# Key and query stacks of the first two head groups made by selection products instead of through DRAM, with the opening work dealt out anew

## The chip, the cores and the metric

The kernel runs on one core of one Trainium2 chip. The metric is the device time of one execution in microseconds (us). Each kernel is run several times, and the median is compared.

## The reference

It is a two-layer pre-norm decoder on x of shape (4, 512, 128), float32, with six residual sublayers, each on a layer norm of x. The change touches only the first, a latent causal attention with 16 heads of width 8 and a latent width of 32:

```python
k_eff = (W_dq.T @ W_uq.T @ W_uk).reshape(nh, hs, kvl)
v_eff = (W_uv.T @ W_o.T).reshape(kvl, nh, hs).transpose(1, 0, 2)
c_kv = x @ W_dkv.T
q = (x @ W_dq.T @ W_uq.T).reshape(B, T, nh, hs).transpose(0, 2, 1, 3)
q_lat = jnp.einsum('bhtd,hdl->bhtl', q, k_eff)
attn = jnp.einsum('bhtl,bsl->bhts', q_lat, c_kv) / math.sqrt(hs)
attn = jnp.where(causal_mask[None, None], -jnp.inf, attn)
attn = jax.nn.softmax(attn, axis=-1)
ctx = jnp.einsum('bhts,bsl->bhtl', attn, c_kv)
y = jnp.einsum('bhtl,hld->bhtd', ctx, v_eff).transpose(0, 2, 1, 3).reshape(B, T, C)
```

Behind it stand a cross-attention with gelu, a mixture feed-forward, a gated linear recurrence with its own inner feed-forward, a projection and an expert feed-forward with a last norm.

## The kernel before

The engines' instruction streams are written by hand, one block for each engine (`nc.Block`), and meet on semaphores (`S[...]`). No scheduler moves anything. What an engine issues stands in the order of its block, and a waiting instruction holds back all behind it on that engine.

**Folding the weights (line 1177).** PE multiplies the small weight matrices into three 128x128 matrices for queries, keys and values, in six products `fold(0)` to `fold(5)`. VectorE copies each result out of PSUM, in the order 0 to 5 (line 775), with two of the four normalised tiles `a_xn` behind the copies 1 and 3. Between the products PE runs `keep_warm`: a product of ones with ones whose result nobody reads. Each of the f32 products stands twice in the trace.

**Projecting.** For batch 0, `norm_piece` transposes the four normalised token tiles, ScalarE copies them to `a_xT`, and `k_piece`, `q_piece` and `v_piece` give keys, queries and values as heads by tokens. ScalarE rounds keys and queries to `qk_hi`, and VectorE takes the rest as `qk_lo`.

**Stacks.** Scores are computed at the reduced f32 format (fp32r), so a head's 8 rows of queries stand three times among each other (high, low, high) against high, high, low of the keys. Four heads are a group G: 16 groups in all (4 batches of 4), and for each a query stack `qm` of 96 rows and four key stacks `km`, one for each head, with zeros in the other heads' rows. Rows 96 to 99 are extra: in `km` a one in the head's own row (`key_rows`, line 527, on ScalarE), in `qm` the negated row maxima, by which the second score product comes out with the maximum subtracted. There are three stack buffers (`NSTACK`). The stacks of all groups but group 0 go through DRAM: SP writes `qk_hi` and `qk_lo` in six DMAs of 256 KB (line 266), waits for all of them (`scratch_written`), and reads a stack back in five DMAs (lines 294 and 298). A DMA issue keeps SP's queue for 0.3 to 0.6 us. The stack of group 0 is made without DRAM (`own_stack`, line 1308): PE multiplies `qk_hi` and `qk_lo` by selection matrices `own_sel`, ScalarE copies the query stack to `qm` twice (line 570), and VectorE the four key stacks with the other heads' rows set to zero (line 789).

**The attention loop.** A group's scores come in five units of 1024 columns. `s_unit(G, u)` multiplies queries by keys and adds the causal mask (lines 1233, 1238, 1244), VectorE takes the row maxima (`maxima`, lines 744 to 750), and after the fifth unit PE transposes them (`max_rows`, line 1261) and ScalarE puts them into `qm` (line 562). `t_unit(G, u)` computes the scores again, now as keys by queries (line 1253), ScalarE takes the exponential (line 587), GpSimd sets the entries above the diagonal to zero (line 388), and `values` multiplies by V (line 1276). Units of both kinds take three pairs of PSUM banks in turn (`score_units`), so a unit waits for the reader of the unit three places ahead of it. In PE's `group(b, g)` the `s_unit`s of group G+1 stand among the `t_unit`s of group G.

**Order around the change.** PE runs the `s_unit`s of group 0, then the group loop, which begins with `s_unit(1, 0)`. `keep_warm` writes bank 7. Behind the key copies VectorE runs five `maxima` of group 0, then of group 1 the first, the four `a_xn` tiles of batch 1 (line 727), and the other four. GpSimd runs the small steps of the norms (lines 367 and 370), `value_operand` (line 376), two memsets and then the causal selections.

Of the kernel before, what the change touches and what calls it, by code (L numbers as in the profile page):

```python
# [77 lines left out]
NSTACK = 3  # L78
NGROUPS = B * NG
# [22 lines left out]
def decoder_kernel(nc, x, ctxn, ctxT, attnw, selw, restw, rowsw, tw1, tw2, gb2row, out):  # L102
    es = ExitStack()
    with es:
# [48 lines left out]
        own_sel = sb("own_sel", [P, 4, SH], F32R, att)  # L153
# [60 lines left out]
        def bank(i, n=1):  # L214
            return ps[:, i, :] if n == 1 else ps[:, i:i + n, :]

        names = """x_loaded xs_loaded1 xs_loaded2 xs_loaded3 attnw_loaded restw_loaded ctx_loaded fold_psum fold_copied
            att_sum att_stats att_aggr att_var km_cleared0 km_cleared1 km_cleared2 km_ones qm_cleared vx_cleared neg_cleared sel_cleared own_head_set own_psum own_queries own_keys scratch_written act_const pool_const dve_const pool_step dve_step a_ln_var
# [18 lines left out]
        def stack_uses(G):  # L237

            return G // NSTACK + (G % NSTACK > 0)

# [17 lines left out]
        def _(sp):  # L258
# [54 lines left out]
            stack(1)  # L313
            stack(2)
# [29 lines left out]
        def _(pool):  # L344
# [101 lines left out]
            value_buffer()  # L446
            for G in range(NGROUPS):
# [59 lines left out]
        def _(act):  # L507
# [7 lines left out]
            clear(qm[:].rearrange("p n m (i t) -> p (n m i) t", i=NT), 2 * NSTACK * NT, S["qm_cleared"])  # L515
            act.wait_ge(S["attnw_loaded"], 16)
            act.wait_ge(S["sel_cleared"], 1)
            own = wa("ident")[:, 0:HG * HS].rearrange("p (j d) -> p j d", j=HG)
            for n, places in enumerate(OWN_PLACES):
                blocks = own_sel[:, n].rearrange("p (j pl d) -> p j pl d", j=HG, pl=3)  # L520
                for pl in places:
                    act.activation(blocks[:, :, pl, :], own, ACT.Copy).then_inc(S["act_const"], 1)
            act.activation(ident_b[:], wa("ident"), ACT.Copy).then_inc(S["act_const"], 1)
            for n in range(2):
                last = act.activation(mask_b[:, n, :], wa("mask"), ACT.Copy)
            last.then_inc(S["act_const"], 1)

            def key_rows(n):

                act.wait_ge(km_cleared[n], 1)  # L530
                for j in range(HG):
# [1136 lines left out]
```

## Time and profile before

| | us |
|---|---|
| median of 3 runs | 414.15 |
| the 3 runs | 408.52, 414.42, 414.15 |
| the profiled execution | 409.8 |
| its span in the profile | 408.1 |

The profile shows one execution. Its span is 1.7 us shorter than the time of the same execution; the rest lies around it. PE is busy for 93% of the span, VectorE for 70%, ScalarE for 56% and GpSimd for 33%, and the mean granted clock of PE is 0.975 of full.

A row of the timeline has start, duration, engine, line, operation and count, and in brackets how long the engine sat idle before it and who released it. A row of the chain of waits has start, duration and what ran. A row of a group by shape has the count, the busy time, the mean duration in ns of one, the idle time before them and its releaser. A row of the windows has for each engine the busy time and the number of instructions, and then the granted clock of PE (1.00 is full), the busy share of the DMA engines and their rate. PEld is PE's weight load.

### The profile page before, as it was taken

The numbers are of one execution on the slowest core, as the hardware profiler recorded it, in microseconds if no ns is written. First come the engines' busy times: TensorE is split into PE (matmuls) and PEld (weight loads), VectorE is DVE, ScalarE is ACT, GpSimd is POOL, SyncE is SP. The second block draws the span as 40 slices with busy tenths as digits, with TensorE's granted clock in tenths as the row PEclk, the third lists the DMA queues.
The fourth block names the chain that finished last, engine by engine and source line by source line (L and its number), as shares of the span: only waits on it lengthen the run. The fifth ranks groups of instructions, "written<-read, shape, count | busy, mean of one in ns | idle before, by whom it ended". The sixth has DMA issues, their size and how long they took to land.

```text
span 408.1 us, 6460 instructions
## 1 busy us (share of the span) xinstructions
PE 381.2 (93%) x2394; PEld 238.1 (58%) x2394; DVE 285.8 (70%) x774; ACT 228.9 (56%) x309; POOL 135.5 (33%) x260
## 2 busy tenths in 40 slices
PE   8969999999999999999997999999998798999992
PEld 6746666556666656655643557546644554758661
DVE  6577567666787677767748635447198979998576
ACT  7466555555666555555731531485789976133530
POOL 5102122424243322236613110402014232658861
PEclk9779999999999999999999999999999899999998
DMA  2350844445765921220000000000000000000003
GB/s 93 118 179 7 272 153 126 126 143 186 167 162 129 269 69 58 59 60 0 2 2 0 1 2 2 1 0 2 0 0 2 0 0 0 2 1 2 0 21 85
DMA packets 16792, 25.52 MB, mean 63 GB/s; under 512 B 2379, under 2 KB 6603, under 8 KB 16760
## 3 DMA queue, kind: packets, MB, share of 16 engines
q1 hardware_dynamic: 16760, 25.10, 21.4%
q8 instruction: 19, 0.31, 0.3%
q14 instruction: 13, 0.11, 0.1%
HBM read 17.76 MB, written 7.34 MB: 62 GB/s over the span
## 4 chain that ended last, share of the span: by engine, by line
PE 71%; DVE 15%; ACT 6%; issue 3%; DMA 2%; SPq 1%; POOL 1%; POOLq 0%; DVEq 0%
PE ps L1410 13%; PE ps L1233 10%; PE ps L1276 10%; PE ps L1253 9%; PE ps L1418 9%; PE ps L1430 4%; PE ps L1244 2%; PE ps L1285 2%; DVE hid L1054 2%; PE ps L1261 2%; PE ps L1296 1%; PE ps L1202 1%; PE ps L1504 1%; DVE tiles L1076 1%; PE ps L1291 1%
## 5 line engine op out<-in xcount | busy, mean ns | idle before, releaser
L587 ACT ACTIVATE probs<-ps 128x1024 f32<-128x1024 f32 x80 | 81.9, 1025 | 65.5 <-PE ps L1253 65.3
L1233 PE MATMUL ps<-km,qm 128*128 128x512 f32 (+3 forms) x256 | 70.2, 373 | 3.9 <-DMA km<-qk_stacks 3.8
L388 POOL TENSOR_SCALAR_AFFINE_SELECT probs<-probs 128x256 f32<-128x256 f32 (+1 forms) x80 | 36.3, 454 | 82.1 <-ACT probs L587 82.0
L1233 PEld LDWEIGHTS ps<-km,qm 128*128 128x128 f32 x256 | 43.0, 196 | 33.0 <-issue 19.0
L1253 PE MATMUL ps<-qm,km 128*128 128x512 f32 (+3 forms) x256 | 59.4, 343 | 1.2 <-DVE negmax L750 0.6
L744 DVE TENSOR_REDUCE negmax<-ps 128x2 f32<-128x1024 f32 x32 | 38.9, 1217 | 19.8 <-PE ps L1238 19.7
L1276 PE MATMUL ps<-probs,vx 128*32 128x256 f32 (+3 forms) x512 | 47.7, 445 | 0.6 <-POOL vx L376 0.4
L1410 PE MATMUL ps<-tiles,rw 128*128 128x512 f32 x96 | 45.2, 599 | 0.5 <-DVE xc L1032 0.5
L1253 PEld LDWEIGHTS ps<-qm,km 128*128 128x128 f32 x256 | 37.9, 193 | 3.8 <-DVE negmax L750 1.1
L747 DVE TENSOR_REDUCE negmax<-ps 128x2 f32<-128x768 f32 x32 | 30.5, 954 | 10.3 <-PE ps L1244 9.4
L1418 PEld LDWEIGHTS ps<-rw,hid 128*128 128x128 f32 x256 | 31.2, 199 | 5.1 <-ACT hid L701 1.6
L1418 PE MATMUL ps<-rw,hid 128*128 128x128 f32 x256 | 32.1, 283 | 1.8 <-ACT hid L701 0.8
L1410 PE MATMUL ps<-xc,rw 128*128 128x512 f32 x64 | 28.8, 595 | 1.8 <-ACT gate_g L659 1.0
L632 ACT ACTIVATE tiles<-ps 128x512 f32<-128x512 f32 x21 | 12.5, 594 | 31.3 <-PE ps L1285 31.3
L1244 PE MATMUL ps<-mask_b,ident_b 128*128 128x256 bf16 x96 | 27.2, 283 | 0.0
L750 DVE TENSOR_REDUCE negmax<-ps 128x4 f32<-128x1024 f32 x16 | 19.5, 1222 | 10.8 <-PE ps L1244 10.8
L386 POOL TENSOR_SCALAR_AFFINE_SELECT probs<-probs 128x256 f32<-128x256 f32 x32 | 13.0, 407 | 41.2 <-ACT probs L587 41.2
L1410 PEld LDWEIGHTS ps<-tiles,rw 128*128 128x128 f32 x96 | 16.4, 191 | 17.5 <-issue 12.3
L407 POOL TENSOR_TENSOR rstd<-vareps,halfpow 128x4 f32<-128x4 f32 x24 | 24.4, 1015 | 2.0
L824 DVE TENSOR_SCALAR tiles<-xs,meanvar,rstd 128x128 f32<-128x128 f32 x64 | 20.1, 376 | 6.8 <-POOL rstd L407 3.5
L464 POOL TENSOR_TENSOR rstd<-meanvar,halfpow 128x4 f32<-128x4 f32 x4 | 4.9, 1228 | 50.8 <-DVE meanvar L818 50.8
L1276 PEld LDWEIGHTS ps<-probs,vx 128*32 128x32 f32 x512 | 10.1, 108 | 19.7 <-issue 15.8
(186 smaller groups left out, 675.3 us busy)
## 6 DMA issues: line engine op xcount, KB each, us to landing
qm<-qk_stacks SPq DMA_DIRECT2D x15, 384.0 KB
qk_stacks<-qk_hi SPq DMA_DIRECT2D x16, 256.0 KB, 5.0
tw_sb<-in_tw SPq DMA_DIRECT2D x8, 512.0 KB, 6.4
km<-qk_stacks SPq DMA_DIRECT2D x60, 48.0 KB
rw<-in_restw SPq DMA_DIRECT2D x4, 664.5 KB, 4.6
qk_stacks<-qk_lo SPq DMA_DIRECT2D x8, 256.0 KB, 5.1
xs<-in_x SPq DMA_DIRECT2D x4, 256.0 KB, 3.4
out<-tiles SPq DMA_DIRECT2D x4, 256.0 KB, 2.3
```

What stands on the lines that cost most here:

```text
L388: pool.affine_select(out=v[:, :, 0:P], in_=v[:, :, 0:P], pattern=[[0, n], [1, P]], compare_op=ALU.is_ge, fill=0.0, base=0, channel_multipl ...
L407: last = pool.tensor_tensor(rstd[:, b, 0:NT], vareps[:, b, 0:NT], halfpow[:, 0:NT], ALU.pow)
L587: act.activation(probs[:, G % 2, u * UNIT:(u + 1) * UNIT].rearrange("p (a n) -> p a n", a=2), bank(2 * slots["keys", G, u], 2), ACT.Exp, s ...
L744: last = dve.tensor_reduce(neg[:, 2 * u:2 * u + 2, 3], s, AX.X, ALU.max, negate=True)
L747: dve.tensor_reduce(neg[:, j:j + 2, 2], s[:, :, 0:384], AX.X, ALU.max, negate=True)
L824: last = dve.tensor_scalar(dst(b, i), xs[:, b, i, :], meanvar[:, b, i, 0:1], rstd[:, b, scales + i:scales + i + 1], ALU.subtract, ALU.mult)
L1233: pe.matmul(s[:, c:c + w], qm[:, n, 0, i * P:(i + 1) * P], km[:, n * HG + j, 0:w], start=(c % 512 == 0), stop=False)
L1244: last = pe.matmul(both, ident_b[:], mask_b[:], start=False, stop=True)
L1253: last = pe.matmul(s[:, c:c + w], km[:, n * HG + j, i * P:(i + 1) * P], qm[:, n, 1, T - w:T], start=True, stop=True)
L1276: last = pe.matmul(ps[j * VW:(j + 1) * VW, 7, T - w:T], vx[:, i, g * HG + j, :], probs[:, g % 2, u * UNIT + c:u * UNIT + c + w], start=(i ...
L1410: last = pe.matmul(bank(n), lhsT, rhs, start=(m == 0), stop=(m == len(products) - 1))
L1418: last = pe.matmul(bank(4 + b)[:, i * P:(i + 1) * P], lhsT, rhs, start=(m == 0), stop=(m == len(these) - 1))
```

## The change

`OWN = 2`: the stacks of groups 0 and 1 are both made by selection products. `own_sel` doubles to 128x768 (12 small ScalarE copies instead of 6), and SP reads only the stack of group 2 from DRAM at the start. PE now runs ten selection products instead of four, in each group the high parts ahead of the low ones. Group 0's key product runs twice, into banks 4 and 3: VectorE makes the key stacks of heads 0 and 1 from bank 4, ScalarE those of heads 2 and 3 from bank 3. ScalarE makes all four of group 1. The second query copy of group 0 moves behind the key stacks.

The fold chain runs in the order 0, 1, 3, 2, 4, 5. VectorE copies 0, 2, 4 and 5, and ScalarE copies 1 and 3. All four `a_xn` tiles stand between VectorE's copies of 2 and 4. The memset of `negmax` moves behind the copies. The mask copies of ScalarE move behind `a_xT`. The key rows and the clearing of the third `km` buffer move from ScalarE to GpSimd, where one copy of 4x2048 does the rows of a whole group. `v_piece` of batch 0 moves from ahead of the selection products to behind `t_unit(0, 0)`, into bank 7, and its ScalarE copy behind the first exponential.

```diff
-            return G // NSTACK + (G % NSTACK > 0)
+            return G // NSTACK + (G % NSTACK >= OWN)
...
             sp.wait_ge(S["scratch_written"], 96)
-            stack(1)
-            stack(2)
+            for G in range(OWN, NSTACK):
+                stack(G)
...
+            def key_rows(n):
+
+                pool.wait_ge(km_cleared[n], 1)
+                rows_of = wa("ident")[SH:SH + HG, SH:SH + HG].unsqueeze(2).broadcast_to([HG, HG, T])
+                pool.tensor_copy(km[SH:SH + HG, n * HG:(n + 1) * HG, :], rows_of).then_inc(S["km_ones"], 1)
...
                     attention_rstd(1)
-                    value_operand(0)
...
                 for u in range(NU):
                     causal(G, g, u)
+                    if G == 0 and u == 2:
+                        value_operand(0)
...
             value_buffer()
+            pool.memset(km[:, 2 * HG:].bitcast(F32), 0.0).then_inc(km_cleared[2], 1)
+            pool.wait_ge(S["attnw_loaded"], 16)
+            pool.wait_ge(km_cleared[2], 1)
+            for n in range(NSTACK):
+                key_rows(n)
+            pool.wait_ge(S["km_ones"], NSTACK)
...
+            def own_queries(G, m):
+
+                act.wait_ge(S["own_psum"], 3 if G == 0 else 5)
+                act.wait_ge(S["qm_cleared"], 1)
+                act.activation(qm[0:SH, G, m, :], ps[0:SH, 5 + G, :], ACT.Copy).then_inc(S["own_queries"], 1)
+
+            def own_keys(G, heads):
+
+                act.wait_ge(S["own_psum"], 2 if G == 0 else 4)
+                act.wait_ge(S["own_head_set"], 2)
+                act.wait_ge(km_cleared[G], 1)
+                for j in heads:
+                    act.activation(km[0:SH, G * HG + j, :], ps[0:SH, 3 if G == 0 else 7, :], ACT.Copy,
+                                   scale=own_head[0:SH, j:j + 1]).then_inc(S["own_more"], 1)
+
             norm_piece(0, 6)
+            mask_copies()
             k_piece(0, 1)
             q_piece(0, 0)
...
-            v_piece(0, 2)
-            key_rows(1)
-            clear(km[:, 2 * HG:].rearrange("p j (i t) -> p (j i) t", i=NT), HG * NT, km_cleared[2])
-            key_rows(2)
+            own_queries(0, 0)
+            own_keys(0, (2, 3))
+            own_queries(0, 1)
+            own_queries(1, 0)
+            own_queries(1, 1)
+            own_keys(1, range(HG))
...
+            fold_copy(fold_a, 0, P, 1)
+            fold_copy(fold_b, 2, LAT, 4)
+            attention_norm(0)
+            fold_copy(wk_T[:], 4, P, 5)
+            fold_copy(wv_T[:], 5, P, 6)
+            dve.memset(negmax[:], 0.0).then_inc(S["neg_cleared"], 1)
             attention_stats(1)
...
-                for j in range(HG):
+                for j in range(2):
...
-            own_stack(4, 1, 2)
-            own_stack(3, 0, 0)
-            keep_warm(6)
+            own_stack(4, 1, 2, 0, False)
+            own_stack(3, 1, 2, 0, False)
+            own_stack(5, 0, 0, 0, False)
+            own_stack(4, 1, 2, 0, True)
+            own_stack(3, 1, 2, 0, True)
+            own_stack(5, 0, 0, 0, True)
+            own_stack(7, 1, 2, 1, False)
+            own_stack(6, 0, 0, 1, False)
+            own_stack(7, 1, 2, 1, True)
+            own_stack(6, 0, 0, 1, True)
             for u in range(NU):
                 if u == 0:
-                    pe.wait_ge(S["own_queries"], 2)
+                    pe.wait_ge(S["own_queries"], 1)
                     pe.wait_ge(S["own_keys"], 2)
                 elif u == 1:
-                    pe.wait_ge(S["v_ready"], 1)
-                    pe.wait_ge(S["own_keys"], HG)
+                    pe.wait_ge(S["own_more"], 2)
+                elif u == 2:
+                    pe.wait_ge(S["own_queries"], 2)
                 s_unit(0, u)
...
+                if G == 0:
+                    pe.wait_ge(S["own_queries"], 4)
+                    keep_warm(2, 6)
+                    pe.wait_ge(S["own_more"], 4)
                 s_unit(G + 1, 0)
+                if G == 0:
+                    keep_warm(6, 6)
...
+                if G == 0:
+                    pe.wait_ge(S["own_more"], 6)
                 s_unit(G + 1, 1)
                 pe.wait_ge(S["rows_ready"], G + 1)
                 t_unit(G, 0)
+                if G == 0:
+                    v_piece(0, 7)
```

PE between the fold chain and the first scores, in the kernel before (L1181 a fold, L1171 `keep_warm`, L1194 the norm's transposes, L1202, L1199 and L1206 keys, queries and values, L1313 and L1316 the selection products):

```order
L1181 MATMUL ps<-av_sb,aw 128x128
L1171 MATMUL ps<-ones 128x128
L1194 MATMUL ps<-aw,a_xn 128x128 x4
L1171 MATMUL ps<-ones 128x128 x3
L1202 MATMUL ps<-a_xT,wk_T 128x512
L1199 MATMUL ps<-a_xT,wq_T 128x512
L1206 MATMUL ps<-wv_T,a_xT 128x128 x4
L1313 MATMUL ps<-qk_hi,own_sel 96x512
L1171 MATMUL ps<-ones 128x128
L1316 MATMUL ps<-qk_lo,own_sel 96x512
...
L1171 MATMUL ps<-ones 128x128 x6
L1233 MATMUL ps<-km,qm 128x512
```

and in the changed kernel (L1208, L1201, L1224, L1232, L1229 and L1341 are the same in that order, L1263 the scores):

```order
L1208 MATMUL ps<-av_sb,aw 128x128 x2
L1224 MATMUL ps<-aw,a_xn 128x128 x4
L1201 MATMUL ps<-ones 128x128 x3
L1232 MATMUL ps<-a_xT,wk_T 128x512
L1229 MATMUL ps<-a_xT,wq_T 128x512
L1341 MATMUL ps<-qk_hi,own_sel 96x512 x3
L1341 MATMUL ps<-qk_lo,own_sel 96x512 x3
L1341 MATMUL ps<-qk_hi,own_sel 96x512 x2
L1341 MATMUL ps<-qk_lo,own_sel 96x512 x2
L1263 MATMUL ps<-km,qm 128x512
```

The value products and seven `keep_warm` calls left this stretch, and six selection products came in.

ScalarE over the same stretch and up to the first exponentials, before (L522 fills `own_sel`, L532 is a key row, L540 `a_xT`, L553 and L547 the high parts, L557 the values, L512 a clearing, L562 the maxima rows):

```order
L522 ACTIVATE own_sel<-aw 128x4x8 x6
L523 ACTIVATE ident_b<-aw 128x128
L525 ACTIVATE mask_b<-aw 128x128 x2
L532 ACTIVATE km<-ones,aw 4x512 x4
L540 ACTIVATE a_xT<-ps 128x512
...
L570 ACTIVATE qm<-ps 96x512 x2
L557 ACTIVATE v_all<-ps 128x512
L532 ACTIVATE km<-ones,aw 4x512 x4
L512 ACTIVATE km<-ones 128x2048
L532 ACTIVATE km<-ones,aw 4x512 x4
L562 ACTIVATE qm<-ps 4x512
```

and in the changed kernel (L532 is now a fold copy, L540 fills `own_sel`, L578 and L586 are the query and key stacks):

```order
L532 ACTIVATE wq_T<-ps 128x128
L532 ACTIVATE av_sb<-ps 32x128
L540 ACTIVATE own_sel<-aw 128x4x8 x12
L541 ACTIVATE ident_b<-aw 128x128
L550 ACTIVATE a_xT<-ps 128x512
...
L578 ACTIVATE qm<-ps 96x512
L586 ACTIVATE km<-ps,own_head 96x512 x2
L578 ACTIVATE qm<-ps 96x512 x3
L586 ACTIVATE km<-ps,own_head 96x512 x4
L572 ACTIVATE qm<-ps 4x512
```

Twelve key rows and a clearing left ScalarE, and six key stacks, two query copies, two fold copies and six `own_sel` copies came to it.

GpSimd ahead of its first causal selection, in the changed kernel (L455 is the clearing, L370 the key rows, L374 and L377 the norm's small steps; the rows of L455 and L370 are new there):

```order
L374 TENSOR_SCALAR vareps<-meanvar 128x4
L377 TENSOR_TENSOR rstd<-vareps,halfpow 128x4
L363 MEMSET vx 128x64
L455 MEMSET km 128x2048
L370 CAST km<-aw 4x2048 x3
L374 TENSOR_SCALAR vareps<-meanvar 128x4
L377 TENSOR_TENSOR rstd<-vareps,halfpow 128x4
```

The norm's steps for batch 1 now stand behind three large copies.

## Rows read from the trace of the kernel before

**Rows 1.** Windows: busy time of each engine, granted clock, DMA share, GB/s

```profile
6.00:9.00 3.00, 2.33 (x13) 1.48 (x12) 1.90 (x8) 2.92 (x6) 1.17 (x2) 0.92 0.00 0
9.00:12.00 3.00, 3.00 (x14) 2.77 (x14) 1.45 (x9) 0.60 (x1) 0.48 (x2) 0.50 0.00 0
...
23.70:27.40 3.70, 0.00 (x0) 0.01 (x1) 2.38 (x4) 2.95 (x5) 0.00 (x0) 0.75 0.85 255
27.40:32.30 4.90, 4.88 (x17) 3.37 (x18) 3.27 (x6) 0.82 (x2) 0.00 (x0) 0.50 0.28 76
...
60.00:200.00 140.00, 138.85 (x1063) 85.07 (x1063) 103.61 (x245) 83.48 (x100) 50.41 (x108) 1.00 0.41 113
```

**Rows 2.** The chain that ended last, first 60 us: start, duration, what ran

```profile
11.33 1.28 PE ps L1171 x6
12.61 1.72 PE ps L1202 x2
...
18.22 3.89 DMA qk_stacks<-qk_lo
...
23.78 3.51 DMA km<-qk_stacks
```

**Rows 3.** Timeline of all engines: PE from the query product to the second group

```profile
14.11 1.63 PE L1199 MATMUL ps<-a_xT,wq_T 128*128 128x512 f32 x2
...
19.17 0.50 PE L1233 MATMUL ps<-km,qm 128*128 128x512 f32 x1
...
27.42 0.77 PE L1233 MATMUL ps<-km,qm 128*128 128x512 f32 x1 [3.81 <-DMA km<-qk_stacks]
...
32.72 0.71 PE L1253 MATMUL ps<-qm,km 128*128 128x512 f32 x2
...
38.70 0.75 PE L1253 MATMUL ps<-qm,km 128*128 128x256 f32 x4 [0.59 <-DVE negmax L750]
```

**Rows 4.** Timeline of VectorE, 3 to 33 us

```profile
3.62 0.91 DVE L769 MEMSET negmax<- 128x1024 f32 x1 [0.16 <-issue]
...
7.08 0.60 DVE L727 TENSOR_SCALAR a_xn<-xs,meanvar,rstd 128x128 f32<-128x128 f32 x2 [0.88 <-POOL rstd L370]
...
17.34 2.72 DVE L789 TENSOR_SCALAR km<-ps,own_head 96x512 fp32r<-96x512 f32 x4 [0.25 <-PE ps L1316]
...
20.21 2.35 DVE L744 TENSOR_REDUCE negmax<-ps 128x2 f32<-128x1024 f32 x2
...
24.87 1.21 DVE L750 TENSOR_REDUCE negmax<-ps 128x4 f32<-128x1024 f32 x1
29.02 1.23 DVE L744 TENSOR_REDUCE negmax<-ps 128x2 f32<-128x1024 f32 x1 [2.94 <-PE ps L1238]
30.17 1.11 DVE L727 TENSOR_SCALAR a_xn<-xs,meanvar,rstd 128x128 f32<-128x128 f32 x4
31.19 1.22 DVE L744 TENSOR_REDUCE negmax<-ps 128x2 f32<-128x1024 f32 x1
```

**Rows 5.** Timeline of all engines, ScalarE's part of the first 23 us

```profile
4.96 0.83 ACT L522 ACTIVATE own_sel<-aw 128x32 fp32r<-128x32 f32 x6
...
11.37 0.60 ACT L540 ACTIVATE a_xT<-ps 128x512 f32<-128x512 f32 x1 [2.42 <-PE ps L1194]
...
15.77 0.60 ACT L547 ACTIVATE qk_hi<-ps 128x512 fp32r<-128x512 f32 x1 [0.82 <-PE ps L1199]
...
18.04 1.08 ACT L570 ACTIVATE qm<-ps 96x512 fp32r<-96x512 f32 x2 [1.67 <-PE ps L1316]
...
19.63 2.55 ACT L532 ACTIVATE km<-ones,aw 4x512 fp32r<-4x512 f32 x4
```

**Rows 6.** GpSimd's groups by shape, whole span: count, busy, mean ns, idle before

```profile
L478 POOL TENSOR_TENSOR side<-xs,y 128x512 f32<-128x512 f32 x4 | 6.8, 1711 | 0.0
...
L376 POOL COPY vx<-v_all 128x512 f32<-128x512 f32 x4 | 2.4, 610 | 6.9 <-ACT v_all L557 6.9
...
L348 POOL MEMSET km<- 128x2048 f32 x1 | 1.8, 1804 | 0.0
```

More of the change, by code:

```diff
@@ L78 @@
 NSTACK = 3
+OWN = 2
 NGROUPS = B * NG
@@ L768, in _, with fold_copy @@
             dve.memset(km[:, HG:2 * HG].bitcast(F32), 0.0).then_inc(km_cleared[1], 1)
[L769 removed]
             dve.wait_ge(S["x_loaded"], 16)
             attention_stats(0)
[L773 to L777 removed]
+            def fold_copy(dst, n, r, after):
+                dve.wait_ge(S["fold_psum"], after)
+                dve.tensor_copy(dst, ps[0:r, n, 0:P]).then_inc(S["fold_copied"], 1)
+            fold_copy(fold_a, 0, P, 1)
[4 more added lines that the diff above has]
+            dve.memset(negmax[:], 0.0).then_inc(S["neg_cleared"], 1)
             attention_stats(1)
@@ L1167, in _, with keep_warm @@
         def _(pe):
-            def keep_warm(n):
+            def keep_warm(n, at=7):
                 for _ in range(n):
-                    pe.matmul(bank(7)[:, 0:P], ones[:], ones[:], start=True, stop=True)
+                    pe.matmul(bank(at)[:, 0:P], ones[:], ones[:], start=True, stop=True)
             pe.wait_ge(S["pool_const"], 1)
@@ L1305, in _, with own_stack @@
             q_piece(0, 0)
-            v_piece(0, 2)
-            pe.wait_ge(S["act_const"], 6)
-            def own_stack(at, n, lhs):
-                high, low = qk_hi[:, 0, n, :], qk_lo[:, 0, n, :]
-                pe.wait_ge(S["qk"[n] + "_hi"], 1)
-                pe.matmul(ps[0:SH, at, :], own_sel[:, lhs], high, start=True, stop=False)
-                keep_warm(1)
-                pe.wait_ge(S["qk"[n] + "_lo"], 1)
-                pe.matmul(ps[0:SH, at, :], own_sel[:, lhs + 1], low, start=False, stop=True).then_inc(S["own_psum"], 1)
-            own_stack(4, 1, 2)
-            own_stack(3, 0, 0)
-            keep_warm(6)
+            pe.wait_ge(S["act_const"], 12)
+            def own_stack(at, n, lhs, G, low):
+                part = (qk_lo if low else qk_hi)[:, 0, n, :]
+                pe.wait_ge(S["qk"[n] + ("_lo" if low else "_hi")], 1)
+                last = pe.matmul(ps[0:SH, at, :], own_sel[:, G, lhs + low], part, start=not low, stop=low)
+                if low:
+                    last.then_inc(S["own_psum"], 1)
+            own_stack(4, 1, 2, 0, False)
[8 more added lines that the diff above has]
+            own_stack(6, 0, 0, 1, True)
             for u in range(NU):
                 if u == 0:
-                    pe.wait_ge(S["own_queries"], 2)
+                    pe.wait_ge(S["own_queries"], 1)
                     pe.wait_ge(S["own_keys"], 2)
                 elif u == 1:
-                    pe.wait_ge(S["v_ready"], 1)
-                    pe.wait_ge(S["own_keys"], HG)
+                    pe.wait_ge(S["own_more"], 2)
+                elif u == 2:
+                    pe.wait_ge(S["own_queries"], 2)
                 s_unit(0, u)
```

78 lines of the change are left out of this document (34 added, 44 removed).

## The prediction

> **What bounds the kernel now.** I read the windows first, to see where PE does not run at full rate. From 60 to 200 us PE is busy for 138.85 of 140 us at a granted clock of 1.00 [rows 1]: the attention loop is bound by PE, the change leaves it alone, and what is won ahead of it should move it forward as a whole. In the first 33 us it is different. PE has a hole of 3.70 us from 23.7 with no matmul in it, then 4.9 us at clock 0.50, the 1.2 GHz level, and it was already at 0.50 from 9 to 12 us [rows 1].
>
> The chain of waits says why. The first keys are ready after 1.72 us of products that start at 12.61, behind 1.28 us of warming products [rows 2]. From 18.22 it follows a DMA that writes the low parts to DRAM, for 3.89 us, and from 23.78 one that reads stack 1 back, for 3.51 us [rows 2]. The first score product of group 1 waits until 27.42 for that DMA, with PE idle for 3.81 us [rows 3]. VectorE, which had finished the last maxima of group 0 at 26.08 (24.87 + 1.21), stands still for 2.94 us until 29.02 [rows 4].
>
> So two things stand between 0 and 33 us: a serial chain up to the first scores at 19.17 [rows 3], and the way through DRAM. Group 0's maxima on VectorE, 20.21 to 26.08, lie between them.
>
> **First part, up to the first maximum.** The two f32 fold products of keys and values stood ahead of the transposes on PE, with VectorE copies between them, so the transposes ended at 11.33, where the warming products begin [rows 2], although two a_xn tiles were already being written at 7.08 [rows 4]. Now the four tiles come together, and the last fold products do not wait for each other. The new start of a_xn has two floors. The rstd of GpSimd released it at 7.08 [rows 4], and the negmax memset of 0.91 us [rows 4] no longer stands ahead of the statistics. The doubled own_sel memset takes back about 0.3 us of it, so rstd comes about 0.5 us earlier, at 6.6. The other floor is the copy of fold 2, which I put at 6.75: fold 0's copy is where it was, and there is one product behind it. Four tiles at 0.30 (0.60 for two [rows 4]) end at 7.9, and the last transpose at about 8.3.
>
> ScalarE must then be free for a_xT. From 5.9 it has two fold copies (some 0.3 each, my value from the small copies of this size), 12 own_sel copies at 0.14 (0.83 for six [rows 5]), 1.66 in all, and ident_b, 0.3: 8.4. So a_xT starts at 8.4 where it started at 11.37 [rows 5]. Three warming products stand on PE behind the transposes and take 1.28 us at the low clock [rows 2], to 9.6 or 9.7. The key product starts there instead of at 12.61. That is **2.9 us**.
>
> From the key product to the first maximum it was 7.60 us, 12.61 to 20.21 [rows 2, 4]. Now: keys 1.72 [rows 2], queries 1.42 (up to 15.75, ahead of the copy at 15.77 [rows 5]), the high part 0.60 [rows 5] and the low part about 0.7, to 14.15. The query stack of group 0 is the sixth selection product and ends, at the low clock, near 15.45. One query copy of 0.54 (1.08 for two [rows 5]) opens the scores, where both had to be done before; PE starts them at 16.0 and VectorE its maximum 1.04 later, the distance from 19.17 to 20.21 [rows 3, 4]. That is 7.4 us and a gain of 0.2 only, because three selection products now stand ahead where each was one of two. If the clock comes back earlier, which dense work from 8 us on makes likely, the query product and the selection products lose part of their low-clock price: a 512-wide score product is 0.50 at the high and 0.77 at the low clock [rows 3]. All of that together is worth up to 0.8 us more. I take 0.3 of it, so **0.5 us** here.
>
> VectorE's two key stacks (0.68 each, from 2.72 for four [rows 4]) start at about 14.7 and end at 16.05, with the query copy. ScalarE makes the other two behind its query copy. No row shows a ScalarE copy from PSUM with a scale for each row. The bounds are the same copy without scale, 0.54, and the key row with a scale from SBUF, 0.64 (2.55 for four [rows 5]). I take 0.6, since the operand is like the second and the source like the first. They end at 17.3, the second unit starts then, and VectorE wants it at 18.3. This costs nothing; up to 1.0 each would still be nearly hidden.
>
> **Second part, the hole.** Group 1's stacks come from PE. On ScalarE they follow with two query copies and the late one of group 0 (1.6) and four key stacks (2.4), and end at 21.3. Group 1's first unit must wait for the maximum of group 0's third unit anyway, about 20.7, and needs only the first two of these stacks, 20.1. It is done before VectorE has finished group 0 (17.1 + 5.87 = 23.0). So the 2.94 us of idle time on VectorE [rows 4] are gone: **2.94 us**. PE's 3.81 us and its low clock behind them do not come on top. They ran beside VectorE's waiting and working, and from 20.21 on VectorE is the one that is waited for.
>
> **Third part, up to where PE binds again.** In the kernel before it took 3.70 us from VectorE's 29.02 to PE's t_unit(0, 1) at 32.72 [rows 3, 4]. Now VectorE has the same three pieces without gaps, 1.22 + 1.11 + 1.22 [rows 4], and PE follows at once: 3.55. A gain of **0.15 us**. From 32.72 to 38.70 [rows 3] the order is as before, at the high clock. The moved value products (0.55 us of PE) and their copy (0.6) fall while VectorE does the maxima of group 1, and the exponentials wait for that: nothing. If that cover went, they would cost 0.35.
>
> **GpSimd** gets a clearing (1.80 [rows 6]) and three key-row copies of 2048 elements a partition. No row has this copy. From the single-input copy it is 4 x 0.61 = 2.4 us, from the memset of the same size 1.8, and from the costliest two-input operation on 512 elements 4 x 1.71 = 6.8 [rows 6]. I take 2.4, the same kind of operation. They run from 9.0 to 16.3, and rstd of batch 1 is there at 17.5. The four a_xn of batch 1 want it at 24.2. Up to 4.6 us for one copy this is hidden. Its waiting users are VectorE's a_xn and behind them four maxima of group 1.
>
> Here one of the Trainium skill's rules speaks against the change. The rows show GpSimd's operations at very different rates, 610 ns for a copy and 1711 ns for a two-input addition of the same 512 elements [rows 6]. "GPSIMD Engine Reference", section 3.1, has about 2.6 cycles an element for two inputs, and section 1 says that its SBUF interfaces are shared with VectorE and contend with it. Taken at 2.6 cycles and its 1.2 GHz, one copy would be an estimated 4.4 us, which the slack still holds, so that the sum would be the same.
>
> **DMA.** Stack 2 is now the first read. The last write is issued at about 16, lands 3.9 later [rows 2] at 20, and the stack took 5.2 us from there for stack 1 (22.1 to 27.4 [rows 2, 3]), so 25.3. It is wanted by the unit that stood near 37 and now stands near 31. The later stacks and weight loads hang on PE's progress and move with it.
>
> **The sum.** 2.9 + 0.5 + 2.94 + 0.15 = 6.5 us. The profiled execution took 409.8 us, its span 408.1. So 409.8 - 6.5 = **403.3 us**. The median of the three runs is 414.15, but they lie at 408.5 and twice above 414, 5.7 apart. The page shows an execution of the lower kind and can't say what the others did. I forecast a run of the lower kind. The bound of about 2% is 8.3 us of 414.15, that is 405.9.
>
> **Rivals.**
>
> A. *The clock does not fall at all in the opening.* PE was busy for 2.33 of 3.00 us between 6 and 9 and fell to 0.50 behind it [rows 1]. The changed fold chain leaves PE a little more to do in that time. For it: it would be a matter of some tenths of a microsecond of work. Against it: PE still waits for fold copies and tiles between 6.5 and 8. Then warming, keys, queries and selection products come about 2.5 us sooner than in my sum (1.28 and 1.72 halve): 400.8. The rows have two levels only. "TensorE: Matmul & The Clock Gate", Part 1, says the same, with the low one as the state after idleness; by it the new kernel, with no long hole left at 24 us, has no reason to fall a second time, and my sum agrees. 15%.
>
> B. *The same gain on the upper level.* If the median falls on runs like the two above 414, it is 403.3 + 5.7 = 409.0. For it: two of three runs shown. Against it: what is removed, a wait for DMA with a clock drop behind it, is the kind of thing that varies. 20%.
>
> C. *The new first unit is no earlier.* ScalarE becomes the bound: it carries 12 own_sel copies ahead of a_xT and ten between the selection products and group 1's second unit. If its pieces come some 0.3 later each, or PE's first-in-line selection products wait in a bad order, the opening gives 0.5 instead of 3.4 and only the hole is gained: 406.3. The slack that I find for each piece speaks against it. 10%.
>
> D. *GpSimd's copies are slow, and the kernel is slower.* The place is the GpSimd queue between 9 us and rstd of batch 1. Every microsecond of one copy above 4.6 delays a_xn of batch 1, and with it the maxima of group 1, by three. The gain is gone at about 6.8 a copy, just the upper bound from [rows 6]. At 8.5 it would be 11.7 - 6.5 = 5 us slower, 415, and the first scores would wait too. For it: narrow operands (four partitions) with a change of type stand in no row. Against it: the plain copy is at 0.61. 7%.
>
> The forecast has the remaining 48%. For the range I take 400 to 410: it holds A, the forecast, C and B, and leaves out D and the tails. Faster by over 2%, so under 405.9: forecast and A make 63%, but a new measurement of the kernel before may fall at its lower level, against which 6.5 us are 1.6%; I put it at 0.52. Within 2%: 0.41. Slower by over 2%: 0.07.
>
> **What would show it.** Right, if the first maxima start near 17, group 1's first score product near 21 without a DMA wait, VectorE has no gap between the maxima of groups 0 and 1, and the t_unit row that stood at 38.70 stands near 32.3. The first part is wrong if a_xT starts later than 9 or the first score product later than 16.5. GpSimd's price is wrong if the row-copy group shows over 4.6 us. The third part is wrong if the exponentials of group 0, not VectorE, set the pace. And if that t_unit row comes 6 us earlier but the end does not, the gain was given back in the loop, which would contradict my reading of PE as its bound.

## The result and the profile after

| | before | changed |
|---|---|---|
| median, 20 runs each | 411.65 us | 407.89 us |
| lowest and highest | 407.26, 414.71 | 405.49, 413.86 |
| ratio to before (95% interval) | | 0.9909 (0.9881 to 0.9937) |
| profiled execution, its span | 409.8, 408.1 | 405.49, 403.8 |

Thirteen of the changed kernel's 20 runs lie within the spread of the kernel before. It is faster by 0.9%, which the interval separates from no change. The forecast of 403.3 us lay 6.5 us, or 1.6%, below the profiled 409.8 that it was worked out from, and 2.6% below the 414.15 known at the time. Between the two profiled executions the gain is 4.3 us. The 411.65 replaces 414.15, since the first three runs happened to lie high. The ratios, here and below, leave out the slow runs of either kernel, so some differ by a few thousandths from the quotient of the medians.

The windows of the changed kernel, the same stretches as in [rows 1]:

```profile
6.00:9.00 3.00, 1.73 (x10) 1.16 (x9) 2.82 (x5) 1.78 (x14) 2.82 (x4) 1.00 0.00 0
9.00:12.00 3.00, 1.42 (x10) 1.30 (x9) 2.84 (x4) 0.93 (x3) 3.00 (x2) 0.86 0.00 0
23.70:27.40 3.70, 3.68 (x27) 2.97 (x27) 3.70 (x8) 0.89 (x2) 0.00 (x0) 1.00 0.55 168
27.40:32.30 4.90, 4.90 (x34) 3.93 (x34) 3.42 (x5) 4.15 (x6) 1.15 (x3) 1.00 0.00 2
60.00:200.00 140.00, 138.73 (x1070) 85.59 (x1072) 103.14 (x246) 84.45 (x100) 50.74 (x108) 1.00 0.41 111
```

The hole at 23.7 us is gone: PE is busy for 3.68 of 3.70 us at clock 1.00, where [rows 1] have 0.00 and 0.75, and the half clock behind it is gone too. But between 6 and 12 us PE is now busy for 1.73 and 1.42 of 3 us, less than before, while VectorE and GpSimd are both busy nearly all the time. The timelines of VectorE and GpSimd show with what (the counterpart of [rows 4]):

```profile
6.46 4.18 DVE L753 TENSOR_SCALAR a_xn<-xs,meanvar,rstd 128x128 f32<-128x128 f32 x4
10.57 0.28 DVE L800 COPY wk_T<-ps 128x128 f32<-128x128 f32 x1
...
11.21 0.91 DVE L807 MEMSET negmax<- 128x1024 f32 x1 [0.16 <-issue]
12.04 0.80 DVE L741 BATCH_NORM_STATS2 stats<-xs 128x6 f32<-128x128 f32 x4
```

```profile
6.64 1.91 POOL L455 MEMSET km<- 128x2048 f32 x1
8.68 5.57 POOL L370 CAST km<-aw 4x2048 fp32r<-4x2048 f32 x3
```

In a narrower window VectorE's timeline has the last tile by itself:

```profile
8.62 2.03 DVE L753 TENSOR_SCALAR a_xn<-xs,meanvar,rstd 128x128 f32<-128x128 f32 x1
```

The four tiles take 4.18 us, where two took 0.60 in [rows 4]. The timeline of PE shows the steps in which they came:

```profile
7.09 0.33 PE L1224 MATMUL ps<-aw,a_xn 128*128 128x128 f32 x1
8.68 0.44 PE L1224 MATMUL ps<-aw,a_xn 128*128 128x128 f32 x2 [1.27 <-DVE a_xn L753]
10.70 0.33 PE L1224 MATMUL ps<-aw,a_xn 128*128 128x128 f32 x1 [1.58 <-DVE a_xn L753]
```

One tile is ready in time, two more at 8.68, when GpSimd's memset (6.64 + 1.91 = 8.55) is over, and the last at 10.70, when the first of its three copies (1.86 each, to about 10.54) is over. The same GpSimd work did nothing to VectorE's copies out of PSUM, its memset and its bn_stats, which ran beside the second and third copy at their usual 0.28, 0.91 and 0.80 us.

The chain that ended last shows what follows up to the key product (the counterpart of [rows 2]), with six passes of warming and then the keys:

```profile
11.03 1.07 PE ps L1201 x6
12.10 1.75 PE ps L1232 x2
```

Behind this the rest is as forecast. Timelines of ScalarE, VectorE and PE:

```profile
11.07 0.60 ACT L550 ACTIVATE a_xT<-ps 128x512 f32<-128x512 f32 x1 [3.29 <-PE ps L1224]
```

```profile
19.08 2.36 DVE L770 TENSOR_REDUCE negmax<-ps 128x2 f32<-128x1024 f32 x2 [1.05 <-PE ps L1268]
...
24.87 1.22 DVE L770 TENSOR_REDUCE negmax<-ps 128x2 f32<-128x1024 f32 x1
26.00 1.11 DVE L753 TENSOR_SCALAR a_xn<-xs,meanvar,rstd 128x128 f32<-128x128 f32 x4
27.02 1.22 DVE L770 TENSOR_REDUCE negmax<-ps 128x2 f32<-128x1024 f32 x1
```

```profile
34.41 0.74 PE L1283 MATMUL ps<-qm,km 128*128 128x256 f32 x4 [0.59 <-DVE negmax L776]
```

VectorE has no gap between the maxima of groups 0 and 1 (the last of group 0 starts at 23.74 and group 1's first at 24.87), and from the first maximum to the t_unit row it takes 15.33 us, 19.08 to 34.41, where it was 18.49 [rows 3, 4]. That row and the end are 369.4 us apart in both traces: 408.1 - 38.70 and 403.8 - 34.41.

### The profile page after: what moved, and what is told of

It reads as the page before. It is cut to its first block, busy times and chain, and to the rows that moved or that the text cites. A ratio compares the mean times of both kernels' runs of the same rounds, so it can differ in the third digit from the quotient of the medians.

```text
span 403.8 us, 6463 instructions
## 1 busy us (share of the span) xinstructions
PE 378.2 (94%) x2394; PEld 234.7 (58%) x2394; DVE 287.5 (71%) x770; ACT 224.8 (56%) x312; POOL 143.2 (35%) x264
## 4 chain that ended last, share of the span: by engine, by line
PE 72%; DVE 16%; ACT 6%; issue 3%; POOL 2%; POOLq 0%; DVEq 0%
PE ps L1455 13%; PE ps L1263 11%; PE ps L1306 10%; PE ps L1283 10%; PE ps L1463 9%; PE ps L1475 4%; PE ps L1274 2%; PE ps L1315 2%; DVE hid L1084 2%; PE ps L1291 2%; PE ps L1326 1%; PE ps L1232 1%; DVE a_xn L753 1%; PE ps L1236 1%; PE ps L1549 1%
## 5 line engine op out<-in xcount | busy, mean ns | idle before, releaser
L1263 PE MATMUL ps<-km,qm 128*128 128x512 f32 (+3 forms) x256 | 68.8, 368 | 0.3
L1263 PEld LDWEIGHTS ps<-km,qm 128*128 128x128 f32 x256 | 42.0, 193 | 29.3 <-issue 14.8
```

The source lines that it names most:

```text
L1263: pe.matmul(s[:, c:c + w], qm[:, n, 0, i * P:(i + 1) * P], km[:, n * HG + j, 0:w], start=(c % 512 == 0), stop=False)
```

## The experiments

The theory after the result, H: a running GpSimd instruction of this kind holds back VectorE's tensor_scalar from SBUF to SBUF until it ends. Rivals: S, the two engines share bandwidth for as long as both have work; N, GpSimd has nothing to do with it.

### GpSimd's work behind the tiles

```diff
             value_buffer()
+            pool.wait_ge(S["a_ln_norm"], NT)
             pool.memset(km[:, 2 * HG:].bitcast(F32), 0.0).then_inc(km_cleared[2], 1)
```

> The changed kernel, with GpSimd's clearing of the third key buffer and its three key-row copies held back until VectorE has written all four normalised tiles of batch 0. Theory H (a running GpSimd instruction that writes SBUF holds back VectorE's tensor_scalar from SBUF to SBUF until it ends): the four tiles take 1.1 to 1.2 us instead of 4.18, end at 7.7, the key product starts at 9.5 to 9.8 instead of 12.1, the first maximum at 16.4 to 17.1 instead of 19.08, and the time falls by 2 to 2.7 us against the changed kernel, to a ratio of about 0.985 of the kernel before. Rival N (GpSimd has nothing to do with it; ScalarE's twelve small copies or the order on VectorE make the tiles slow): the tiles still take about 4 us and the time stays. Rival S (both share bandwidth): as H here.

Measured: median 406.15 us, ratio 0.987 (0.9831 to 0.9909); in this run and the next three the kernel before had 411.9 us. VectorE's timeline:

```profile
7.61 1.09 DVE L754 TENSOR_SCALAR a_xn<-xs,meanvar,rstd 128x128 f32<-128x128 f32 x4
...
16.98 2.35 DVE L771 TENSOR_REDUCE negmax<-ps 128x2 f32<-128x1024 f32 x2 [1.06 <-PE ps L1269]
```

The tiles take 1.09 us. N has fallen. They start 1.15 us later than in the changed kernel, because the weights landed later in this execution (the first fold started at 6.09 instead of 4.81), and still the first maximum is at 16.98, 2.1 us earlier, and the t_unit row at 32.31. The tiles ended at 8.70 instead of 7.7 and the key product started at 10.63 instead of 9.5 to 9.8, for the same reason. The median is 1.7 us under the changed kernel's 407.89, where 2 to 2.7 was expected. But the span is 404.4, no shorter than 403.8: from the t_unit row to the end it took 372.1 us.

### The same work in small pieces

The clearing became eight memsets of 256 elements, and each key-row copy four of 512:

```diff
-            pool.memset(km[:, 2 * HG:].bitcast(F32), 0.0).then_inc(km_cleared[2], 1)
+            for c in range(8):
+                last = pool.memset(km[:, 2 * HG + c // 2, 256 * (c % 2):256 * (c % 2) + 256].bitcast(F32), 0.0)
+            last.then_inc(km_cleared[2], 1)
...
-                pool.tensor_copy(km[SH:SH + HG, n * HG:(n + 1) * HG, :], rows_of).then_inc(S["km_ones"], 1)
+                for j in range(HG):
+                    last = pool.tensor_copy(km[SH:SH + HG, n * HG + j:n * HG + j + 1, :], rows_of[:, j:j + 1])
+                last.then_inc(S["km_ones"], 1)
```

> The changed kernel with GpSimd's clearing in eight pieces of 256 elements and each key-row copy in four of 512, in the same place. Theory H (hold until the running instruction ends): VectorE gets in between the pieces, each tile waits 0.2 to 0.5 us at most, and the four tiles take 1.5 to 3 us together; the time lies between the changed kernel and the one with the rows held back. Rival S (the two engines share bandwidth for as long as GpSimd has work): 4 us as before. Rival N: 4 us as before.

Measured: median 406.81 us, ratio 0.9872 (0.9816 to 0.9927). Timelines of VectorE and GpSimd:

```profile
8.26 1.46 DVE L757 TENSOR_SCALAR a_xn<-xs,meanvar,rstd 128x128 f32<-128x128 f32 x4
```

```profile
6.63 2.28 POOL L458 MEMSET km<- 128x256 f32 x8
9.04 6.78 POOL L371 CAST km<-aw 4x512 fp32r<-4x512 f32 x12
```

GpSimd was at work during all of it, with the same bytes, and the tiles took 1.46 us instead of 4.18, just under the 1.5 to 3 expected. The median lies, as expected, between 406.15 and 407.89, but with four runs it is not separable from either. S, as it was stated, has fallen: cutting the instructions short is enough to free VectorE.

### An extra memset in the kernel before

```diff
             attention_rstd(0)
+            pool.wait_ge(S["vx_cleared"], 1)
+            pool.memset(vx[:], 0.0).then_inc(S["vx_cleared"], 1)
+            pool.wait_ge(S["vx_cleared"], 2)
             value_buffer()
```

> The kernel before with one more memset of 2048 elements a partition on GpSimd (the value buffer cleared a second time), placed behind rstd of batch 0, so that it runs from 7.0 to 8.8 beside the first normalised tiles. Theory H: the first or second tile ends only when the memset does, at about 8.9 instead of 7.4 to 7.7, the fold copies behind it on VectorE start 1.2 us later, and the first maximum comes 1.0 to 1.5 us later than 20.21; GpSimd's own memset keeps its 1.8 us. Rivals N and S: N no shift at all; S the memset gets longer and the tiles take perhaps twice their 0.3.

Measured: median 413.69 us, ratio 1.0031 (0.9992 to 1.0069). The two timelines:

```profile
7.09 1.86 DVE L730 TENSOR_SCALAR a_xn<-xs,meanvar,rstd 128x128 f32<-128x128 f32 x2 [1.05 <-POOL rstd L370]
8.87 0.46 DVE L778 COPY av_sb<-ps 32x128 f32<-32x128 f32 x2
```

```profile
7.00 1.80 POOL L447 MEMSET vx<- 128x2048 f32 x1
```

Two tiles take 1.86 us and end with the memset, and the fold copies behind them start at 8.87 instead of 7.60. GpSimd keeps its 1.80 us. So VectorE waits and GpSimd does not, which H says and S does not. The first maximum came at 20.88, 0.7 us later than in [rows 4], less than the 1.0 to 1.5 expected; a part of the loss was taken up by products that ran at another clock (the key product took 1.47 us instead of 1.92, the query product 1.02 instead of 1.63). The rest was gone by the t_unit row, which stands at 38.14 against 38.70, since VectorE waited 1.77 us for group 1 here and 2.94 in [rows 4]. So in the time there is no loss clear of the noise.

### Group 1's stacks through DRAM again

`OWN = 1` in the changed kernel, without the four selection products, query copies and key stacks of group 1.

> The changed kernel with OWN = 1: group 1's stacks come through DRAM again, all else of the change stays. If the hole is worth what the prediction says (2.94 us at VectorE): VectorE idles 3.5 to 4 us ahead of the first maximum of group 1 (group 0 ends at 24.9, the stack lands near 27.0, the first unit's maximum near 28.5), PE is at half clock behind it, and the t_unit that stands at 34.41 in the changed kernel comes at 37.5 to 38.5: 3 to 4 us slower than the changed kernel, about as slow as the kernel before. Rival: the changed kernel's opening alone gives its 4 us and the stacks nothing: then no slower than the changed kernel.

Measured: median 416.84 us, ratio 1.0129 (1.0081 to 1.0176). PE's timeline around the hole:

```profile
28.67 0.76 PE L1260 MATMUL ps<-km,qm 128*128 128x512 f32 x1 [3.61 <-DMA km<-qk_stacks]
...
30.02 2.88 PE L1198 MATMUL ps<-ones 128*128 128x128 f32 x12
32.69 1.06 PE L1288 MATMUL ps<-aw,negmax 128*100 128x128 f32 x4
```

VectorE idled for 3.19 us ahead of group 1's first maximum, a little under the 3.5 to 4 expected. The t_unit row came at 42.52 instead of 37.5 to 38.5. The changed kernel's repeat below had its first maximum at the same place (21.29, here 21.21) and this row at 36.63, so the DRAM path costs 5.9 us there, where 3 to 4 was expected. It costs more than the hole, because the PE work behind it ran at a granted clock of 0.50 up to 33 us, and the six calls of `keep_warm` that the new order puts ahead of the transposed maxima took 2.88 us on the path. They are a cover in the changed kernel (1.56 us beside VectorE's maxima) and a load in this one. So the stacks from PE are not merely worth something: without them the new order would be slower than the kernel before.

### Where the 2.7 us behind the attention come from

The window rows of PE around 213 us. In the changed kernel's profile:

```profile
209.00:213.00 4.00, 2.96 (x18) 1.89 (x16) 2.46 (x12) 0.00 (x0) 1.49 (x3) 1.00 0.00 0
213.00:217.00 4.00, 2.44 (x9) 1.07 (x9) 3.86 (x22) 1.38 (x3) 1.20 (x2) 1.00 0.01 4
217.00:221.00 4.00, 4.00 (x32) 2.05 (x32) 3.93 (x20) 0.60 (x1) 1.20 (x2) 1.00 0.00 0
```

and with GpSimd's work held back:

```profile
209.00:213.00 4.00, 2.27 (x13) 1.45 (x12) 3.10 (x15) 0.60 (x1) 0.75 (x1) 1.00 0.00 0
213.00:217.00 4.00, 3.13 (x10) 1.45 (x8) 2.79 (x13) 0.78 (x2) 2.40 (x4) 0.51 0.00 0
217.00:221.00 4.00, 4.00 (x23) 1.45 (x23) 2.46 (x15) 0.60 (x1) 0.00 (x0) 0.64 0.00 0
```

The instructions are the same, 2 us earlier. Behind the attention PE waits several times for the norm chain and what hangs on it, and in one execution its clock falls to 0.51 there and in the other not. In this light stretch, 208 to 217 us in the first and 206 to 216 in the second, PE has the same idle times of 0.57, 1.04, 0.69 and 0.87 us in both. Theory L: this fall costs the 2.7 us, and whether it comes depends on when the light stretch comes. To test it, warming products went into the waits, in three kernels:

```diff
-            for n, b in in_order(TENSOR_STEPS):
+            def warm_late(n):
+
+                for _ in range(n):
+                    pe.matmul(bank(1)[:, 0:P], ones[:], ones[:], start=True, stop=True)
+
+            for at, (n, b) in enumerate(in_order(TENSOR_STEPS)):
+                warm_late({0: 4, 1: 3, 2: 4, 3: 1, 4: 2}.get(at, 0))
                 tensor_step(n, b)
```

> The changed kernel with GpSimd's work held back, as in the run e1_rows_later, and with fourteen more warming products on PE in its light stretch behind the attention (ahead of the first five steps of the hand-written order). In e1_rows_later the t_unit row came at 32.31, 2.1 us ahead of the changed kernel's 34.41, but the span was 404.4 against 403.8, because PE ran at clock 0.50 around 213 to 220 us, and from that row to the end it took 372.1 us instead of 369.4. Theory L (whether PE's clock falls in this light stretch is decided anew by when it comes, and costs 2.7 us): with PE kept at work there the clock stays at 1.00 in all runs, the rest takes 369.4 us, the span is 401.5 to 402.5, and the median 403.5 to 404.5, a ratio of 0.98. Rival M (the 2.7 us have another cause, and the low clock goes beside it): the rest still takes 372 us.

> The changed kernel with only the fourteen warming products more. Theory L: the median falls from 407.9 towards its lowest level, 405 to 406.5, the spread of 405.5 to 413.9 narrows, and the profile shows no low clock between 205 and 225 us. Rival M: no change. Rival W (the products themselves stand in the way): 1 us slower.

> The kernel before with the same fourteen warming products and nothing of the change. Theory L: its median falls from 411.9 to 409.5 to 410.5, and the runs above 413 go. Then the change is worth 4.3 us between kernels that both keep the clock there, against the 3.8 us between their medians without it. Rival M: no change.

> The changed kernel itself once more, on the same chip as the other three. Median 406 to 409, with runs at 405.5 and above 409. If its trace shows the low clock behind the attention, the rest behind the t_unit row takes 372 us or more instead of 369.4, by theory L; by rival M it takes 369.4 at a low clock too.

Measured, on one chip, with the kernel before at 412.85 us:

| kernel | median us | ratio (95% interval) | t_unit row | from there to the end |
|---|---|---|---|---|
| held back, warm | 403.55 | 0.9766 (0.9736 to 0.9796) | 30.00 | 370.0 |
| changed, warm | 408.28 | 0.9882 (0.9856 to 0.9909) | 34.80 | 370.1 |
| before, warm | 410.86 | 0.9941 (0.9915 to 0.9967) | 39.54 | 370.1 |
| changed, again | 409.67 | 0.9909 (0.9873 to 0.9945) | 36.63 | 372.8 |

The last row has the fall, to 0.50 from 217 to 225 us:

```profile
213.00:217.00 4.00, 2.33 (x12) 1.61 (x12) 2.84 (x13) 0.59 (x1) 1.02 (x1) 0.74 0.00 0
217.00:221.00 4.00, 3.07 (x7) 1.50 (x7) 3.04 (x15) 0.78 (x3) 2.40 (x4) 0.50 0.00 0
221.00:225.00 4.00, 4.00 (x21) 1.77 (x24) 2.43 (x14) 0.60 (x1) 0.00 (x0) 0.50 0.00 0
```

Three executions without the fall and without the products took 369.4 us from the t_unit row (before, changed, extra memset), three of kernels with the products 370.0 to 370.1, and four with the fall 372.1 (held back), 372.1 (small pieces), 372.8 (changed, again) and 373.2 (OWN = 1). The first half of L holds: the fall goes with 2.7 to 3.8 us, the fourteen products with 0.6, and M has fallen. No profile with late products, these three and the two below, has the fall, and four of the seven without them have it. The second half, that the moment decides, is not shown. The executions with the fall have the t_unit row at 32.31, 33.64, 36.63 and 42.52, those without at 34.41, 38.14 and 38.70.

Of the four expectations the first came nearly out: the median of 403.55 is in its range, the span of 400.0 is lower than the 401.5 to 402.5, and this is the only kernel whose whole interval lies more than 2% under the kernel before. The second missed: the median did not go to 405 to 406.5, and its 408.28 is not clearly under the 409.67 of the repeat. In the third the median fell by 2.0 us to 410.86, a little short of 409.5 to 410.5, and the runs above 413 went (highest 411.84). But between the two warm kernels the change is worth 2.6 us in the medians (4.7 at the t_unit row of the two profiles), not the 4.3 expected. The repeat lies above its 406 to 409, and none of its six runs was near 405.5 (lowest 407.38). The opening has levels of its own.

The repeat shows those. The timeline of PE, first of the changed kernel's first profile, then of the repeat:

```profile
4.81 1.04 PE L1208 MATMUL ps<-aw 32*128 32x128 f32 x6
```

```profile
5.18 1.78 PE L1208 MATMUL ps<-aw 32*128 32x128 f32 x6
6.76 0.64 PE L1208 MATMUL ps<-av_sb,aw 128*32 128x128 f32 x2
```

The same six passes take 1.78 us instead of 1.04, and with the start 0.37 later the tiles start 1.2 us later (7.64 against 6.46). The opening runs at the lower rate in some executions and not in others, and the weights land 3.4 to 4.8 us after their issue in the twelve traces. GpSimd's memset runs here before the first tile, and takes 1.80 us instead of the changed kernel's 1.91:

```profile
6.63 1.80 POOL L455 MEMSET km<- 128x2048 f32 x1
```

### Fewer warming products, and the weights first

The first takes the held-back kernel with the products 4, 2 and 3 ahead of the first three steps only; the second also exchanges SP's first two loads.

> The kernel of e5_rows_later_warm with nine late warming products instead of fourteen: four, two and three ahead of the first three steps, none ahead of the two behind them. In e5_rows_later_warm, e6_after_warm and e7_before_warm the stretch from the t_unit row to the end took 370.0 to 370.1 us, 0.6 to 0.7 more than the 369.4 without warming and without a fall. If the products themselves cost that, because some stand ahead of work that was already ready, it now takes 369.5 to 369.8, and the median is 403.2 against 403.55. Rival: the clock falls again behind the attention in some runs, the rest takes 371 or more there, and the median is 404.5 to 405.5.

> The kernel of e9_fewer_warm with SP's first two loads exchanged: the attention weights ahead of the tokens. The first fold started between 4.81 and 6.09 us in ten traces, so the landing of the weights varies. If the weights bind the opening, the folds start at 4.8 to 5.2 in every run, the runs come closer together and the median falls by 0.3 to 0.8 us. Rival: the tokens land 0.5 us later, VectorE's statistics start at 4.2 to 4.5 instead of 3.77, rstd and the normalised tiles come 0.5 us later, and the median rises by 0.3 to 0.5.

Measured, with the kernel before at 410.06 us: 404.58 us, ratio 0.9853 (0.9796 to 0.991), and 403.89 us, ratio 0.9849 (0.9792 to 0.9906). In the profiles the stretch from the t_unit row to the end is 369.4 and 369.3 us (403.4 - 34.01 and 402.8 - 33.46) and has no low clock behind the attention. So without these five products the 0.6 us are gone, in two profiles of two. The medians do not show it: 403.2 was expected for the first and it came to 404.58, on another chip and with both profiled openings at the lower rate. That is in the rival's range, 404.5 to 405.5, but not by its fall. With the weights first, VectorE's statistics waited for the tokens:

```profile
5.19 0.87 DVE L742 BATCH_NORM_STATS2 stats<-xs 128x6 f32<-128x128 f32 x4 [1.33 <-DMA xs<-in_x]
```

They start 1.4 us later (5.19 against 3.77), worse than the rival's 0.5, but a slow fold chain hid most of it; the tiles waited only 0.17 us for rstd. The folds started at 5.18, within the 4.8 to 5.2 expected. The median is 0.7 us lower, but the two are not separable. The fastest version is the held-back one with late warming, 403.55 us with fourteen products on one chip and 404.58 with nine on another. Each is clearly under its kernel before, and between them no experiment decides.

## Why the prediction was wrong, by its own steps

**What bounds the kernel.** Right. A shift at the t_unit row went through to the end one for one, 369.4 us behind it in both profiles. What this reading left out lies behind 200 us: I gave the second half no level of its own, and there the clock decides over 2.7 to 3.8 us between executions of one kernel.

**First part, 2.9 us for the transposes.** This is the step that failed. The two floors for the start of the tiles were right or cautious (6.46 measured, 6.75 put), but the four tiles at 0.30 each were wrong: 4.18 us instead of 1.2, because GpSimd's new memset and key-row copies held VectorE back. So a_xT started at 11.07 instead of 8.4. With warming and the key product the term gave 0.5 us (12.1 in the chain of waits, against 12.61) instead of 2.9. The prediction's own sign for this, a_xT later than 9 or the first score product later than 16.5, came (11.07 and 18.07). The kernel with the hold taken away has 1.09 us for the tiles and the first maximum at 16.98, where 17.1 was forecast. That the number is so close is in part luck: the key product started 0.9 us later than forecast (10.63 against 9.7), as the weights came 1.3 us late, and from there the clock, at 1.00 from 12 us on, gave back 1.0 us (6.35 against 7.4).

**From the key product to the first maximum, 0.5 us.** 7.60 became 6.98 (12.10 to 19.08), so 0.6.

**Second and third part, 2.94 + 0.15.** 15.33 instead of 18.49 us, so 3.16 measured against 3.09. That the half clock behind the hole does not come on top was right for this pair of profiles. It is not so in general: with the hole in the new order it cost 5.9 us. Nor is the gain a fixed one. In all eight profiles with both stacks from PE the stretch takes 15.3 us, but in the other two of the kernel before, with late products and with the extra memset, it takes 17.9 and 17.3. The hole was smaller there, and the gain is 2.6 and 1.9 us. Their rows of group 1's first maximum:

```profile
29.22 1.22 DVE L744 TENSOR_REDUCE negmax<-ps 128x2 f32<-128x1024 f32 x1 [1.70 <-PE ps L1238]
28.53 1.22 DVE L747 TENSOR_REDUCE negmax<-ps 128x2 f32<-128x1024 f32 x1 [1.77 <-PE ps L1241]
```

**GpSimd.** Its own price was right, 1.86 us a copy (2.4 put), 1.91 the memset, and rival D did not come. What was wrong is the cover. I asked who waits for GpSimd's results, and not whom its instructions hold back while they run. In the kernel before GpSimd had only a memset of 0.21 us beside the tiles, so no row there showed it, and I bounded its cost by its queue alone. The Trainium skill's "SBUF — State Buffer", section "Who interferes with whom", states a mechanism that fits: a tensor_scalar of VectorE in a two-port mode and a GpSimd instruction need the same pair of ports, whoever comes first has it for the whole instruction, and the other waits. The three runs on this agree with it, with 1.86 us for two tiles behind one memset; that it is ports, no view here can show. I had weighed the sentence on contention of the Trainium skill's "GPSIMD Engine Reference", section 1, and priced GpSimd as the one to be slowed. The profiles have a small sign of that: the memset took 1.91 and 1.98 us in the two (changed, and changed with late products) where the first tile was running at its issue, and 1.80 where none was, and the copies kept 5.57 us for three in either case.

**Sum.** 0.5 + 0.6 + 3.16 = 4.3 us, the difference of the spans, against 6.5. The forecast of 403.3 us missed the profiled 405.49 by these 2.2 us. The median of 407.89 lies another 2.4 us above, since it mixes levels of which 405.49 is the lowest, and I forecast a run of the lower kind. The medians differ by 3.8 us. The 414.15, against which the 2% were reckoned, was 2.5 us above the median of twenty runs.

**Rivals.** A's price was right and its place nearly: with the hold gone and a full clock throughout, the profile of the held-back, warm kernel has the first maximum at 14.68, 2.4 us ahead of the 17.1 of my sum, and the tile row, a_xT and the key product at 6.52, 8.03 and 8.78:

```profile
14.68 2.36 DVE L771 TENSOR_REDUCE negmax<-ps 128x2 f32<-128x1024 f32 x2 [1.05 <-PE ps L1269]
```

B was the right question and the wrong weight. The levels are there, and two of the places where they arise are now known: the lower rate in the opening (1.2 us at the tiles, more behind them) and the fall behind the attention. C came out in number, since the opening gave 1.1 instead of 3.4, but not by its mechanism: ScalarE was never late. It waited 3.29 us for the transposes.

What stays open: why the clock falls behind the attention in one execution and not in the next was not tried beyond keeping PE busy there, and the spread of the opening was seen but not removed.

## What to carry to other kernels

Work moved to GpSimd "because it is idle" has two prices, its own time and what it holds back: ask which VectorE instructions run beside it. Keep its long instructions away from tensor_scalar operations from SBUF to SBUF on the critical path, or cut them small. When runs of one kernel lie on levels, compare one landmark row and the time from it to the end in several profiles. That separates the change from the levels, which a median of three runs does not. Where a light stretch of PE is known, a few unread products in its waits are cheap insurance (no fall in five profiles, and nine products at no cost to be seen), if they stand only where PE waits anyway.

## What the runs showed of the hardware

- VectorE's tensor_scalar on 128x128 f32 in SBUF took 1.09 us for four alone, 4.18 beside one GpSimd memset and the copies of 2048 elements, and 1.46 beside pieces of 256 and 512. Copies out of PSUM, a memset and bn_stats were not touched.
- A GpSimd copy that writes only four partitions holds VectorE back too: the last tile took 2.03 us beside one.
- In the other direction the traces show at most 0.18 us: the memset of 1.80 us took 1.91 and 1.98 in the two profiles where a tile was running at its issue. No run was made to test this.
- The clock column can miss a low stretch. In the repeat of the changed kernel every window up to 18 us says 1.00, and the key product took 1.92 us there, as long as in the kernel before at 0.50; at 1.00 throughout it took 1.10 (held back, warm). The duration of a known product is the safer sign. A window and the timeline of PE:

```profile
14.00:15.00 1.00, 1.00 (x3) 0.48 (x3) 0.94 (x7) 0.00 (x0) 0.13 (x1) 1.00 0.00 0
```

```profile
13.98 1.92 PE L1232 MATMUL ps<-a_xT,wk_T 128*128 128x512 f32 x2
```

- A scale for each row, read from SBUF, costs ScalarE about 0.1 us on a copy of this size from PSUM: 0.61 each in a row of four, 0.52 each in a row of three without it.

```profile
18.69 1.56 ACT L578 ACTIVATE qm<-ps 96x512 fp32r<-96x512 f32 x3
20.13 2.43 ACT L586 ACTIVATE km<-ps,own_head 96x512 fp32r<-96x512 f32 x4
```
